# The last two pairs and the last batch of a fused attention and mixture-of-experts kernel on a path of their own

### What is the reference?

```python
xn = layernorm(x)                      # x is 8 x 512 x 128
out = x + attn(xn) + ffn(xn)           # ffn: 8 experts, each token goes to 2

# attn: 16 heads of 64
Q, K, V = xn @ Wq.T + bq, xn @ Wk.T + bk, xn @ Wv.T + bv
w = softmax(Q @ K.T * (SCALE * adaptive_scale))     # 512 x 512 for a batch and head
y = xn + (w @ V @ Wo.T + bo)
attn = (y - mean(y)) / sqrt(var(y) + 1e-5) * gamma + beta
```

### What was edited?

The loop ends with pair 63, and each engine has a closing part. The sums of pair 62 (still added up by GpSimd) and of pair 63 (from its four chunks of exponentials directly) are made by matmuls with 64 columns of ones, so that each head's sum stands on all its 64 partitions in `m_ps`; VectorE takes the reciprocal into `e_sum` and multiplies it in itself. For the last batch the accumulated `yacc` is multiplied with the identity and the projections of pairs 60 to 63 are added to it in PSUM, with tokens on the partitions (`y_last` in `st_ps`). VectorE takes the statistics from there; ScalarE's square root and a reciprocal give `rstd`, its table is asked for ahead by a one-element square root; two VectorE operations for each chunk apply mean, gamma, `rstd` and the rest, and the output is stored in two halves. Pairs 60 and 61 are still scaled by GpSimd from `r_rows`.

```diff
-        heads_one, heads_f, ones = sb("heads_one", [P, P], F32R), sb("heads_f", [P, P]), sb("ones_f", [P, Q4])
+        heads_one, heads_f, ones = sb("heads_one", [P, P], F32R), sb("heads_f", [P, P]), sb("ones_f", [P, HD])
...
+        warm = sb("warm", [P, 1])
+        sums_done, last_inv, last_o, y_summed, last_var, last_std, last_rstd, centred, last_ready = (
+            sem(n) for n in ("sums_done", "last_inv", "last_o", "y_summed", "last_var", "last_std", "last_rstd", "centred", "last_ready"))
+        LAST = PAIRS - 1
+        y_last = [st_ps[:, c // 2, c % 2 * P:c % 2 * P + P] for c in range(QT)]
+        sums, inv = [m_ps[:, n] for n in range(2)], [e_sum[:, LAST % 4, n] for n in range(2)]
...
-                    last = nc.tensor.matmul(g_ps[n * Q4:n * Q4 + Q4], ones[:], e_sum[:, (p - 2 + n // 2) % 4, n % 2], start=True, stop=True,
+                    last = nc.tensor.matmul(g_ps[n * Q4:n * Q4 + Q4], ones[:, 0:Q4], e_sum[:, (p - 2 + n // 2) % 4, n % 2], start=True, stop=True,
                                             tile_position=(0, n * Q4))
                 last.then_inc(r_mm, 1)
+
+            if h == 0 and p == LAST:
+                pe.wait_ge(e_added, 3 * LAST)
+                pe.wait_ge(max_done, 4 * PAIRS)
+                for head, rows in HEADS:
+                    last = nc.tensor.matmul(sums[0][rows], ones[:], e_sum[:, (LAST - 1) % 4, head], start=True, stop=True)
+                last.then_inc(sums_done, 1)
...
+        def pe_last(pe):
+
+            pe.wait_ge(exp_done, 4 * PAIRS)
+            for kc in range(4):
+                for head, rows in HEADS:
+                    last = nc.tensor.matmul(sums[1][rows], ones[:], e_sb[:, kc, head], start=kc == 0, stop=kc == 3)
+            last.then_inc(sums_done, 1)
+            for i in (4 * LAST + 2, 4 * LAST + 3):
+                pe_values_in(pe, i)
+            pe.wait_ge(y_added, PAIRS // 2 - 2)
+            for c in range(QT):
+                tok = slice((B - 1) * N + c * P, (B - 1) * N + c * P + P)
+                nc.tensor.matmul(y_last[c], t.yacc[:, tok], t.ident[:], start=c % 2 == 0, stop=False)
+
+            def add_pair(p, c):
+                return nc.tensor.matmul(y_last[c], o_sb[:, p % 4, c * P:c * P + P], t.wo[:, p % NPAIR], start=False, stop=p == LAST and c % 2 == 1)
+
+            pe.wait_ge(last_o, 1)
+            for c in range(QT):
+                add_pair(LAST - 1, c)
+            pe.wait_ge(o_ready, LAST - 1)
+            for c in range(QT):
+                add_pair(LAST - 3, c)
+                add_pair(LAST - 2, c)
+            for half in range(2):
+                pe.wait_ge(last_o, half + 2)
+                for c in (2 * half, 2 * half + 1):
+                    last = add_pair(LAST, c)
+                last.then_inc(y_summed, 1)
...
+        def act_last(act):
+
+            act.wait_ge(consts_set, 6)
+            nc.scalar.activation(warm[:], eps[:], ACT.Sqrt)
+            act.wait_ge(last_var, QT)
+            nc.scalar.activation(rstd[:], mv[:, :, 1], ACT.Sqrt, bias=eps[:]).then_inc(last_std, 1)
+
...
+        def dve_last(dve):
+
+            for n in range(2):
+                dve.wait_ge(sums_done, n + 1)
+                nc.vector.reciprocal(inv[n], sums[n]).then_inc(last_inv, 1)
+                dve.wait_ge(last_inv, n + 1)
+                if n == 0:
+                    dve.wait_ge(o_copied, LAST)
+                    o = o_sb[:, (LAST - 1) % 4]
+                    nc.vector.tensor_tensor(o, o, inv[0], ALU.mult).then_inc(last_o, 1)
+                else:
+                    dve.wait_ge(pv_done, 4 * PAIRS)
+                    for half in range(2):
+                        cols = slice(half * N // 2, (half + 1) * N // 2)
+                        nc.vector.tensor_tensor(o_sb[:, LAST % 4, cols], o_ps[:, cols], inv[1][:, cols], ALU.mult).then_inc(last_o, 1)
+            for c in range(QT):
+                dve.wait_ge(y_summed, c // 2 + 1)
+                nc.vector.bn_stats(stats[:, c], y_last[c]).then_inc(stats_done, 1)
+            dve.wait_ge(stats_done, 4 * B)
+            dve.wait_ge(normed, B - 1)
+            for c in range(QT):
+                nc.vector.bn_aggr(mv[:, c], stats[:, c]).then_inc(last_var, 1)
+            dve.wait_ge(last_var, QT)
+            dve.wait_ge(once, 32)
+            for c in range(QT):
+                nc.vector.scalar_tensor_tensor(y_tok[:, c], y_last[c], mv[:, c, 0:1], gamma[:], ALU.subtract, ALU.mult).then_inc(centred, 1)
+            dve.wait_ge(last_std, 1)
+            nc.vector.reciprocal(rstd[:], rstd[:]).then_inc(last_rstd, 1)
+            dve.wait_ge(last_rstd, 1)
+            dve.wait_ge(centred, QT)
+            dve.wait_ge(beta_added, B)
+            dve.wait_ge(stored, (B - 2) * 16)
+            for c in range(QT):
+                nc.vector.scalar_tensor_tensor(out_sb[:, (B - 1) % 2, c], y_tok[:, c], rstd[:, c:c + 1], rest[:, (B - 1) % 2, c],
+                                               ALU.mult, ALU.add).then_inc(last_ready, 1)
+
...
+        def pool_x(pool, b):
+            pool.wait_ge(x_loaded[b % 2], (b // 2 + 1) * 16)
+            pool.wait_ge(rows_added, 4 * b + 4)
+            nc.gpsimd.tensor_tensor(rest[:, b % 2], rest[:, b % 2], x_in[:, b % 2], ALU.add).then_inc(x_added, 1)
+
+        def pool_beta(pool, b):
+            pool.wait_ge(x_added, b + 1)
+            pool.wait_ge(once, 32)
+            nc.gpsimd.tensor_tensor(rest[:, b % 2], rest[:, b % 2], beta[:].unsqueeze(1).broadcast_to([P, QT, D]), ALU.add)\
+                .then_inc(beta_added, 1)
+
...
-                pool_add(pool, p, 1)
+                if p < LAST:
+                    pool_add(pool, p, 1)
...
-            for p in range(-2, PAIRS + 8):
+            for p in range(-2, PAIRS):
...
-                for g in range(PAIRS // 2):
+                for g in range(PAIRS // 2 - 1):
...
-                store(B - 1)
-                sp.wait_ge(stored, B * 16)
+                store(B - 2)
+                for half in range(2):
+                    sp.wait_ge(last_ready, 2 * half + 2)
+                    chunks = slice(2 * half, 2 * half + 2)
+                    sp.dma_start(by_batch(out, B - 1)[:, chunks], out_sb[:, (B - 1) % 2, chunks]).then_inc(stored, 16)
+                sp.wait_ge(stored, (B + 1) * 16)
```

More of the change, by code:

```diff
@@ L941, in pool_half @@
             if h == 1 and pair_ok(p):
-                pool_add(pool, p, 2)
-                pool_add(pool, p, 3)
+                if p < LAST:
+                    pool_add(pool, p, 2)
+                    pool_add(pool, p, 3)
                 if p % 2 == 1:
@@ L952, in pool_half @@
             if h == 0 and b is not None:
-                pool.wait_ge(x_loaded[b % 2], (b // 2 + 1) * 16)
-                pool.wait_ge(rows_added, 4 * b + 4)
-                nc.gpsimd.tensor_tensor(rest[:, b % 2], rest[:, b % 2], x_in[:, b % 2], ALU.add).then_inc(x_added, 1)
+                pool_x(pool, b)
             b = finishing(p, 2)
             if h == 0 and b is not None:
[L958 to L961, removed]
+                pool_beta(pool, b)
             b = finishing(p, 6)
@@ L1018, in _ @@
                 engine_program(pe, pe_half)
+                pe_last(pe)
             @block.scalar
@@ L1025, in _ @@
                 engine_program(act, act_half)
+                act_last(act)
             @block.vector
@@ L1031, in _ @@
                 engine_program(dve, dve_half)
+                dve_last(dve)
             @block.gpsimd
@@ L1044, in _ @@
                 engine_program(pool, pool_half)
+                pool_x(pool, B - 1)
+                pool_beta(pool, B - 1)
 def build(nc, a, out):
```

### What did one profiled run look like?

One profiled execution on the slowest core, in us unless ns is written; L12 is line 12 of the kernel. 1 busy time (PEld: TensorE's weight loads), 2 busy tenths in 40 slices (PEclk: granted clock), 3 DMA queues, 4 the chain that ended last, 5 costly groups with the idle time before them and its releaser, 6 DMA issues.

```text
span 1138.2 us, 18148 instructions
## 1 busy us (share of the span) xinstructions
PE 1033.5 (91%) x6347; PEld 632.7 (56%) x6347; DVE 667.0 (59%) x862; ACT 634.4 (56%) x1148; POOL 801.9 (70%) x542
## 2 busy tenths in 40 slices
PE   4636999887999999999999999999999999999961
PEld 4536898784555555555555555555555555555420
DVE  6593455344566666656666666666566666666630
ACT  3634666554555556555755665565557556655621
POOL 0364788841777777878787787777877887778782
PEclk9978999998999999999999999999999999999995
DMA  7701222120011110111001111110110011111001
GB/s 223 185 1 38 59 66 65 55 58 25 6 27 31 33 26 24 24 43 26 24 24 43 27 33 33 42 24 24 42 27 24 24 42 28 32 35 41 24 24 37
DMA packets 56965, 47.49 MB, mean 42 GB/s; under 512 B 11104, under 2 KB 45232, under 8 KB 56880
## 3 DMA queue, kind: packets, MB, share of 16 engines
q1 hardware_dynamic: 52528, 37.44, 12.5%
q0 software_dynamic: 4352, 8.92, 3.1%
HBM read 20.64 MB, written 8.91 MB: 26 GB/s over the span
## 4 chain that ended last, share of the span: by engine, by line
PE 72%; issue 2%; POOL 2%; DVE 1%; ACT 0%; POOLq 0%; DVEq 0%
PE o_ps L735 21%; PE st_ps L714 15%; PE m_ps L724 7%; PE st_ps L718 5%; PE st_ps L794 5%; PE st_ps L801 3%; PE g_ps L772 3%; PE st_ps L694 2%; PE st_ps L702 1%; PE st_ps L704 1%; PE st_ps L703 1%; PE st_ps L695 1%; PE st_ps L696 1%; PE g_ps L694 1%; PE g_ps L695 1%
## 5 line engine op out<-in xcount | busy, mean ns | idle before, releaser
L866 DVE TENSOR_REDUCE nmax<-m_ps 128x2 f32<-128x1024 f32 x256 | 311.1, 1215 | 98.1 <-PE m_ps L724 97.5
L926 POOL TENSOR_TENSOR e_sum<-e_sum,e_sb 128x1024 f32<-128x1024 f32 x128 | 304.3, 2377 | 26.1 <-ACT e_sb L811 16.4
L811 ACT ACTIVATE e_sb<-st_ps 128x1024 f32<-128x1024 f32 x256 | 248.8, 1022 | 131.8 <-PE st_ps L718 128.7
L735 PE MATMUL o_ps<-e_sb,v_sb 128*64 128x512 f32 x1024 | 247.7, 605 | 0.0
L926 POOL TENSOR_TENSOR e_sum<-e_sb 128x1024 f32<-128x1024 f32 x64 | 152.8, 2388 | 48.3 <-ACT e_sb L811 47.4
L940 POOL TENSOR_TENSOR o_sb<-o_sb,r_rows 128x512 f32<-128x512 f32 x64 | 80.6, 1280 | 127.4 <-DMA r_rows<-r_inv 127.4
L872 DVE RECIPROCAL r_inv<-g_ps 128x256 f32<-128x256 f32 x64 | 111.9, 1750 | 55.2 <-PE g_ps L772 55.2
L735 PEld LDWEIGHTS o_ps<-e_sb,v_sb 128*64 128x64 f32 x1024 | 62.2, 136 | 113.6 <-issue 74.4
L877 DVE SCALAR_TENSOR_TENSOR q_lo<-st_ps,bias_all,q_hi 128x512 fp32r<-128x512 f32 x64 | 48.0, 750 | 129.5 <-ACT q_hi L842 129.5
L724 PE MATMUL m_ps<-k_hi,q_hi 64*128 64x512 f32 x512 | 115.6, 448 | 4.0 <-DVE nmax L866 2.9
L551 POOL DMA_INDIRECT exp_x_blk<-xn_rows,slot_token x72 | 81.7, 1135 | 36.7 <-PE exp_x_ps L486 21.1
(11 more groups left out here) (195 smaller groups left out, 1612.0 us busy)
## 6 DMA issues: line engine op xcount, KB each, us to landing
r_rows<-r_inv SPq DMA_DIRECT2D x256, 64.0 KB
y_rows<-exp_y_blk SPq DMA_DIRECT2D x36, 128.0 KB
pre_w_in<-in_w_v SPq DMA_DIRECT2D x16, 256.0 KB, 5.0
pre_xn<-in_x SPq DMA_DIRECT2D x4, 512.0 KB, 5.6
xn_rows<-pre_xn SPq DMA_DIRECT2D x4, 512.0 KB, 6.8
x_in<-in_x SPq DMA_DIRECT2D x8, 256.0 KB, 3.1
out<-out_sb SPq DMA_DIRECT2D x8, 256.0 KB, 2.6
exp_x_blk<-xn_rows,slot_token POOLq DMA_INDIRECT x72, 2.9
```

The source lines that it names most:

```text
L735: last = nc.tensor.matmul(o_ps[rows], v_sb[:, p // 4 % 3, kc, c0:c0 + HD], e_sb[:, i % 4, head], start=kc == 0, stop=kc == 3)
L811: nc.scalar.activation(e_sb[:, i % 4], st_ps[:, s % 2 * 2:s % 2 * 2 + 2], ACT.Exp).then_inc(exp_done, 1)
L866: nc.vector.tensor_reduce(nmax[:, p % 2, qt, 0:P:HD], m_ps[:], axis=AX.X, op=ALU.max, negate=True).then_inc(max_done, 1)
L926: nc.gpsimd.tensor_tensor(e_sum[:, p % 4], first, e_sb[:, i % 4], ALU.add).then_inc(e_added, 1)
```

### How long did it take before?

| what | value |
|---|---|
| median of three runs | 1140.53 us (1139.51 to 1141.29) |
| the profiled execution | 1140.02 us |
| its span | 1138.2 us |
| PE busy | 1033.5 us, 91% of the span |
| POOL busy | 801.9 us, 70% |
| DVE busy | 667.0 us, 59% |
| ACT busy | 634.4 us, 56% |

### What happened to the run time?

The kernel now needs 2.3% less time.

| | before | after |
|---|---|---|
| median | 1140.33 us (4 runs, 1139.51 to 1141.29) | 1114.05 us (4 runs, 1112.22 to 1114.20) |
| span of the profiled execution | 1138.2 us | 1112.0 us |

The ratio is 0.9766, with a 95% interval of 0.9749 to 0.9782: 26.3 us less by the medians, 26.2 us by the two spans.

What follows compares the result with a forecast made beforehand. The loop was taken as TensorE-bound, with TensorE still the chain behind it: values matmuls to 1098.35, sums to 1102.0, matmuls to 1107.4, DVE to 1110.6, store to 1116.1. Predicted 1118.5 us, range 1115 to 1122.

Steps and rivals of the forecast that it cites:

- the loop stays as it is: Loop of 64 pairs: bound by TensorE; the change acts behind it, in the 40.8 us from 1097.4 to the end.
- the forecast's rival of 0.4 us more for each pair: Loop: new addresses and wider ones tile slow each pair by 0.4 us, 26 in all, giving 1144 us; slower had chance 0.02.
- the early sums of pair 62 cause no stall: Last loop stretch: POOL's adds end at 1091.05, before TensorE needs them, so only about 0.95 us of work is added.
- the reciprocal hides behind TensorE's work: After the loop: the 3.37 us reciprocal starts at about 1100.4 and ends beside the matmuls, so TensorE remains the chain.
- VectorE needs 3.2 us behind the last matmul: Behind the matmuls on DVE: statistics 0.4, aggregates, subtractions and final products 0.4 + 0.9 + 0.9, waits 0.6, to 1110.6.
- the 5.5 us kept for the store: End of kernel: 5.5 us kept from the last output operation to the end, from 5.55 before, giving 1116.1.
- The 20 matmuls of 128x128: After pair 63's sums: 20 matmuls at 0.27 us each, priced from the experts' kind, 5.4 us, to 1107.4.
- Full clock was expected: Closing part: TensorE does not pause before its last matmuls; half clock would cost up to 9 us more, still faster.

### Why was the prediction right in direction and wrong in its number?

The forecast was 1118.5 us, range 1115 to 1122; the kernel takes 1114.05. The forecast's sum put the end of the span at 1116.1 us, a gain of 22.1; it came at 1112.0, a gain of 26.2.

**The main cause of the gain.** Behind the loop's last matmul the kernel before had a serial chain over all engines, and the change replaces it with a short one. The largest part is the softmax sums of the last pairs: the chain of GpSimd adds, sums on 32 rows, copies by DMA and GpSimd products gives way to sums that stand on all partitions, with a reciprocal and products on VectorE, and the last pair is ready at 1104.17 in place of 1119.04, 14.9 us sooner. From there to the last write of the output it takes 8.1 us less, and from that write to the end 3.3 us less. With the new sums alone, and the old output path, the kernel took 1124.59 us against 1139.37 before, 14.8 us less. With the new output path alone (projection in token layout, statistics from PSUM, two VectorE operations for each chunk) it took 1129.38, 10.0 us less. Together these are 24.8 of the 26.3 us that both bring, and each is uncertain by about 2 us.

**What held.** That the loop stays as it is (TensorE is busy 30.00 of 30.00 us from 1060 to 1090 in both, and the forecast's rival of 0.4 us more for each pair did not come), that the early sums of pair 62 cause no stall (they followed the values matmuls at once and took 1.03 us by their row; the next values matmuls start 0.86 us later than before, where 0.95 had been said without a row for it), that the reciprocal hides behind TensorE's work (1100.02 to 1103.38, TensorE busy to 1106.36), and that VectorE needs 3.2 us behind the last matmul (3.36 measured).

**The step that failed: the 5.5 us kept for the store.** The tail is the time from the last write of the output in SBUF to the end of the span. The prediction took the distance from GpSimd's last operation to the end, 5.55 us before, for the price of a store, and carried it over. It was GpSimd's DRAIN, the last instruction of its sequencer at the end of the attention stage, which ended 5.3 us after that operation, while the store was in by 1135.2. The change moves the start of GpSimd's last operation to 1102.10, the drain ends unseen at 1108.7, and from the last write of the output to the end the last store with its completion takes the 2.28 us that are left. Two kernels show it from both sides. With one memset of 0.10 us on GpSimd put behind the last product, the changed kernel's tail grew from 2.28 to 5.66 us and its time to 1117.54. With the last two products of the kernel before moved from GpSimd to VectorE, its tail fell from 5.55 to 2.7 us and its time by 3.55. What makes this DRAIN long is that GpSimd had issued gathers in the same stage: with the memset kept and the gathers' loads issued by SyncE it lasted 0.171 us in place of 5.411, and the tail was 2.3 us again. This term, 5.5 us where 2.28 were needed, is 3.2 of the 4.1 us by which the end came early.

The Trainium skill, "VectorE: DVE Perf Modes", section "The DRAIN you can't avoid", tells of boilerplate DRAINs from the preamble and postamble, constant at about 12 ns on all five engines. At the start of the kernel before, the DRAINs of four engines took 7 to 10 ns, near that, and GpSimd's took 379 ns. At the end of its attention stage SyncE's took 7 ns and the other four engines' 201 to 6604 ns, with what the engine was still at. So 12 ns is not what a DRAIN costs there, and the measurement decides; whether these are the page's boilerplate is not shown.

**A smaller term: the matmuls.** The 20 matmuls of 128x128 were priced at 0.27 us each from the experts' group, 5.4 us; they held TensorE from 1101.62 to 1106.36, 4.7 us, 0.24 each. The experts' matmuls come in runs of eight instructions, 1.06 us a run. One instruction lasts 0.275 us by its record, and the next starts about 0.11 us after it, so the full length of the last one is counted once in every eight there and once in forty here. The start of this stretch was also 0.4 us early, which makes 1.0 us together for the end of TensorE's part (1106.36 where 1107.4 was said).

**The clock.** Full clock was expected, and granted. Before, TensorE was busy 0.97 of the 13.4 us ahead of the last projection, at a granted clock of 0.50 (1.2 GHz), and ran the projection at 0.52. The columns are the window, its length, the busy time of PE, PEld, DVE, ACT and POOL, the granted clock, the DMA share and GB/s:

```profile
1105.70:1119.10 13.40, 0.97 (x9) 0.01 (x1) 3.37 (x2) 0.00 (x0) 3.77 (x4) 0.50 0.23 59
1119.10:1122.90 3.80, 3.76 (x4) 1.17 (x4) 0.00 (x0) 0.00 (x0) 1.17 (x1) 0.52 0.00 0
```

After, TensorE works without a break to 1106.36 at 1.00 (2.4 GHz). With the new sums and the old projection, those four instructions took 1.96 us at 1.00, where before they took 3.77: 1.8 us less, a by-product of the missing wait. The Trainium skill, "TensorE: Matmul & The Clock Gate", section "What's actually happening", says that the default state is throttled and that activity releases it. The traces agree: 0.50 where TensorE was nearly idle, 1.00 where it worked without a break.

### What carries over to other kernels?

The end of a pipelined kernel is latency, not throughput: a path that is cheap in the loop because it hides (GpSimd adds, copies by DMA) can be the dearest one where nothing is left to hide it, and TensorE, idle there (busy 7.91 of the last 40.8 us before), can do the same sums with redundant rows. Before a tail is carried over in a sum, look at which sequencer is last to leave the block; here GpSimd, having issued gathers, needed 5.3 us more after its last operation, so in this kernel its last operation belongs well ahead of the last store, or on another engine.

### What was not expected of the hardware?

- GpSimd's DRAIN at the end of the attention block ends 5.3 us after its last operation, in a block where it issued gathers, even 16 us after it had issued the last of them (with the late memset: gather at 1095.19 to 1096.17, memset at 1112.49). With the gathers taken off GpSimd the same drain took 0.171 us. What GpSimd does in the 5.3 us is not shown.
- The wait at the block's end is put down to TensorE's sequencer in the view of waits, though TensorE had drained at 1124.3, 13.7 us before GpSimd had.
